# Merging two blocks, reworking a layer norm, and joining two halves of a row maximum on GpSimd

### What is the reference?

```python
xn = _layernorm(x, axis=-1)                       # (x - mean) / sqrt(var + 1e-5)
# attention: B, T, H, D = 4, 1024, 16, 8
q, k, v = jnp.split(xn @ W_qkv + b_qkv, 3, axis=-1)
bias = slopes[:, None, None] * jnp.minimum(idx[None, :] - idx[:, None], 0)
w = jax.nn.softmax(jnp.einsum('bhtd,bhsd->bhts', q, k) * scale + bias[None], axis=-1)
attn = (w @ v, heads put side by side) @ W_proj + b_proj
# feed-forward: F = 512, E = 8 experts of rank 16, top 2
top_v, top_i = jax.lax.top_k(softmax(xn @ gate_w.T + gate_b), 2)
for e in range(E):
    gate = (top_i == e).sum(-1) * top_v.sum(-1)
    h = relu(xn @ wi.T + bi + (xn @ lora_A[e].T) @ lora_B[e].T)
    out = out + gate[..., None] * (h @ wo.T + bo)
return x + attn + out
```

### Which lines change?

1. The norm: no centred copy is kept. The squares are taken by ScalarE from `x` with the negated mean as bias, the inverse root is refined by Newton steps on VectorE (from ScalarE's root for the first three groups, from an integer shift for the last two), and the normed tile is made on VectorE by one tensor_scalar for each tile, where GpSimd made it for a chunk. The groups are five in place of four. Two constants move from VectorE to ScalarE, and the order of the first chunks' work changes.
2. One block in place of two: each engine runs its feed-forward program and then its attention program, with semaphores between them (`wait_scores`, `wait_ring`, `wait_sums`). The last chunk's output product is put into the two empty weighing slots of unit 0, its sum on VectorE after the second step. The turn of unit 0's maxima moves into the last chunk's hidden layer. Five units in place of two stand ahead of the loop.
3. The join of the halves: VectorE's one `min` is dropped; GpSimd makes min(a, b) = b + min(a - b, 0) in three operations ahead of its five.

The core of the diff, without changes of indentation:

```diff
-MAX_LINKS = 5
+MAX_LINKS = 8
...
-    def join_halves(dve, t, v):
-        wait(dve, m_chain, number(t, v) * MAX_LINKS)
-        halves = negmax[:, slot_of(v)].rearrange("p j a h -> p a j h")
-        nc.vector.tensor_tensor(m_min[:, :, :], halves[:, :, :, 0], halves[:, :, :, 1], ALU.min).then_inc(m_ready, 1)
...
     def part_maxima(pool, t, v):
...
-        wait(pool, m_ready, u + 1)
+        halves = negmax[:, slot].rearrange("p j a h -> p a j h")
+        pool.wait_ge(half_used, (u + 1) * HALVES)
         wait(pool, mt_ready, u)
+        link(nc.gpsimd.tensor_tensor(m_min[:, :, :], halves[:, :, :, 0], halves[:, :, :, 1], ALU.subtract))
+        pool.sem_inc(m_settled, 1)
+        nc.gpsimd.tensor_scalar(m_rest[:, 0], m_min[:, :, :], 0.0, None, ALU.min).then_inc(m_chain, 1)
+        k[0] += 1
+        wait(pool, m_chain, u * MAX_LINKS + k[0])
+        link(nc.gpsimd.tensor_tensor(m_min[:, :, :], halves[:, :, :, 1], m_rest[:, 0], ALU.add))
         link(nc.gpsimd.tensor_tensor(m_parts[:, :, 0], m_min[:, :, :], nought[:, :, :], ALU.add))
...
# the norm
-            def centre(dve, k):
+            def means(dve, k):
...
-                nc.vector.tensor_tensor(
-                    xc[:, g, :], acc[:, g, :], mean[:, g].unsqueeze(2).to_broadcast([P, g.stop - g.start, C]),
-                    ALU.subtract).then_inc(s_xc, 1)
...
-                    nc.scalar.activation(heads_out[:, n % NT, n // NT * C:(n // NT + 1) * C], xc[:, n, :], ACT.Square,
-                                         accum_out=ssq[:, n:n + 1]).then_inc(s_ssq, 1)
+                    nc.scalar.activation(heads_out[:, n % NT, n // NT * C:(n // NT + 1) * C], acc[:, n, :], ACT.Square,
+                                         bias=negmean[:, n:n + 1], accum_out=ssq[:, n:n + 1]).then_inc(s_ssq, 1)
...
+            def newton(dve, k, done):
...
+            def normed(dve, n, tile):
+                return nc.vector.tensor_scalar(tile, acc[:, n, :], negmean[:, n:n + 1], rstd[:, n:n + 1], ALU.add,
+                                               ALU.mult)
...
-            def norm(c, par):
-                wait(pool, xt_ready, c - 1)
-                norms.wait(pool, min(c, 2) if isinstance(c, int) and c < CT else 3)
-                nc.gpsimd.tensor_tensor(
-                    xn[:, par], xc[:, bass.ds(c * CT, CT), :],
-                    rstd[:, bass.ds(c * CT, CT)].unsqueeze(2).to_broadcast([P, CT, C]), ALU.mult).then_inc(xn_ready, 1)
...
+        def norm(c, par):
+            wait(dve, xt_ready, c - 1)
+            norms.wait_rsqrt(dve, c if c < 2 else c // 2 + 1)
+            for n in range(CT):
+                last = norms.normed(dve, c * CT + n, xn[:, par, n])
+            last.then_inc(xn_ready, 1)
...
# VectorE's order ahead of the chunks
             norms.start_vector(dve)
+        norm(0, 0)
+        norms.variance(dve, 1)
+        norms.row_sums(dve, 2)
+        norms.invert_root(dve, 1)
+        norm(1, 1)
+        norms.means(dve, 2)
+        norms.scale_bias(dve)
             copy_products(0, 0)
             choose(0, 0)
-            copy_products(1, 1)
             norms.variance(dve, 2)
-            norms.refine(dve, 2)
+        copy_products(1, 1)
+        norms.invert_root(dve, 2)
+        norm(2, 0)
+        choose(1, 1)
             gate_sum(0, 0)
             split_qk(0, 0)
-            choose(1, 1)
-            split_qk(1, 1)
-            norms.row_sums(dve, 3)
-            norms.centre(dve, 3)
...
# TensorE's order ahead of the chunks
-            for c in range(2):
-                turn_x(c, c)
-                products(c, c)
+        turn_x(0, 0)
+        turn_x(1, 1)
+        products(0, 0)
+        products(1, 1)
+        norms.wait_back(pe)
+        shared_part(0, 0, 0)
+        shared_part(0, 0, 1)
             turn_masked(0)
...
# the seam
+            with nc.Block() as block:
...
+                @block.tensor
+                def _(pe):
+                    dense.pe(pe)
+                    attention.pe(pe)
...
+    def last_output(pe, tiles):
+        c = CHUNKS - 1
+        if 0 in tiles:
+            pe.wait_ge(hid_ready, (c + 1) * NF)
+        for n in tiles:
+            for f in range(NF):
+                last = nc.tensor.matmul(psum[:, LAST_Y_BANK, n * P:(n + 1) * P], hid[:, f, n * P:(n + 1) * P],
+                                        wo[:, f], start=(f == 0), stop=(f == NF - 1))
...
                         if i >= LAG:
                             weigh(t, v, i - LAG, 0)
-                        elif not start:
+                elif first(t, v):
+                    dense.last_output(pe, FIRST_SLOTS[i][0])
+                else:
                             weigh(t, v - 1, NT + i - LAG, 0)
...
# VectorE in attention
                         if target(t, v, i // CT):
                             ring_halves(t, v, i)
-                        if i == CT - 1 and not beyond(t, v + 1):
-                            dve.wait_ge(half_used, ring_count(t, v, 1, 0))
-                            steps.join_halves(dve, t, v + 1)
+                if i == LAG - 1 and first(t, v):
+                    dense.add_last_output(dve)
```

More of the change, by code:

```diff
@@ L30 @@
 BF16 = mybir.dt.bfloat16
+I32 = mybir.dt.int32
 ALU = mybir.AluOpType
@@ L91, in wait @@
     eng.wait_ge(sem, value)
[L94 to L103, removed]
 def build(nc, x, w_q, w_k, w_x, w_i, w_b, w_o, w_p, bias_rows, bias_cols, ident_in, iota_in,
@@ new lines, in rsqrt, with wait_rsqrt, scale_bias @@
+                for step in range(3):
+                    newton(dve, k, done + 3 + 3 * step)
+            def normed(dve, n, tile):
+                return nc.vector.tensor_scalar(tile, acc[:, n, :], negmean[:, n:n + 1], rstd[:, n:n + 1], ALU.add,
+                                               ALU.mult)
+            def wait_rsqrt(eng, k):
+                eng.wait_ge(s_chain, LN_ENDS[k])
+            def scale_bias(dve):
+                dve.wait_ge(s_front, 16 * FRONT_LOADS)
+                nc.vector.tensor_scalar(bqs[:, :], bcol[:, BQ:BQ + 1], SCALE, None, ALU.mult).then_inc(s_scaled, 1)
@@ L246, in wait_back, with wait_scaled, wait_doubled, wait_ident @@
                 eng.wait_ge(s_back, 16 * BACK_LOADS)
-            def wait_constants(eng):
-                eng.wait_ge(s_const, 4)
+            def wait_scaled(act):
+                act.wait_ge(s_scaled, 1)
+            def wait_doubled(act):
+                act.wait_ge(s_doubled, 1)
+            def wait_ident(pe):
+                pe.wait_ge(s_ident, 1)
             def blank_values(pool):
@@ L304, in build, with _ @@
             norms.blank_values = blank_values
-            norms.wait_constants = wait_constants
+            norms.wait_scaled, norms.wait_doubled, norms.wait_ident = wait_scaled, wait_doubled, wait_ident
             norms.wait_front, norms.wait_back = wait_front, wait_back
[L307 to L314, removed]
+            norms.row_sums, norms.means, norms.square = row_sums, means, square
+            norms.rsqrt, norms.normed, norms.wait_rsqrt = rsqrt, normed, wait_rsqrt
+            norms.variance, norms.root_of, norms.invert_root = variance, root_of, invert_root
+            norms.scale_bias, norms.make_constants = scale_bias, make_constants
+            dense = dense_programs(nc, tmp, sem, psum, acc, values, brow, bcol, ident, wq, wk, wx, wi, wb, wo, iota,
+                                   bqs, bo2, norms, q_parts, k_parts, steps)
+            attention = attention_programs(nc, tmp, sem, psum, values, heads_out, ident, ident_b, k_stage, q_stage,
+                                           v_stage, factor, acc, wp, out, steps, dense)
+            with nc.Block() as block:
+                @block.gpsimd
+                def _(pool):
+                    dense.pool(pool)
+                    attention.pool(pool)
+                @block.tensor
+                def _(pe):
+                    dense.pe(pe)
+                    attention.pe(pe)
+                @block.scalar
+                def _(act):
+                    dense.act(act)
+                    attention.act(act)
+                @block.vector
+                def _(dve):
+                    dense.dve(dve)
+                    attention.dve(dve)
+                @block.sync
+                def _(sp):
+                    dense.sp(sp)
+                    attention.sp(sp)
 class Steps:
@@ L574, in phase1 @@
     X_BANK = Y_BANK = 0
+    LAST_Y_BANK = 7
     MASK_BANKS = (3, 4)
     SWAPPED, SHIFTED = 12, 14
-    PICK = 18
-    def beyond(c):
-        return isinstance(c, int) and c >= CHUNKS
+    PICK, SUMS = 14, 4
     def early(c):
@@ new lines, in mask_bank, with x_bank, y_bank, pool_program @@
+        return HALF_BANKS[j] if c == 0 else MASK_BANKS[j]
+    def x_bank(c):
+        return HALF_BANKS[0] if c == 1 else X_BANK
+    def y_bank(c):
+        return LAST_Y_BANK if c == CHUNKS - 1 else Y_BANK
+    def pool_program(pool):
+        def residual(c):
+            tiles = acc[:, bass.ds(c * CT, CT), :]
```

(186 more changed lines are left out.)

1228 lines of the change are left out of this document (551 added, 677 removed).

### Where does the old version spend its time?

The page is one execution under the profiler, slowest core; times in us unless marked ns, Lnnn a source line. Parts: engine busy times, 40 slices in busy tenths (PEclk is TensorE's granted clock), DMA queues, the critical chain, the costliest instruction groups (busy, mean ns, idle before and its releaser), DMA issues.

```text
span 877.7 us, 25027 instructions
## 1 busy us (share of the span) xinstructions
PE 825.9 (94%) x8492; PEld 367.0 (42%) x8492; DVE 755.1 (86%) x1444; ACT 616.5 (70%) x808; POOL 328.9 (37%) x550
## 2 busy tenths in 40 slices
PE   3779999897999999999999799999999998999996
PEld 2445656344333434434444244334343442344454
DVE  5976566875999999999999799999999997999922
ACT  3655555223788778778787587787787885788873
POOL 2535555233333333333334234334333342333331
PEclk9979999997999999999999899999999998999999
DMA  5361322201111111111111111111111211111012
GB/s 170 94 183 55 101 77 73 72 1 40 40 40 42 40 39 38 39 48 52 54 38 38 41 40 40 39 38 38 39 39 55 56 43 41 35 46 40 3 38 60
DMA packets 42046, 46.19 MB, mean 53 GB/s; under 512 B 7516, under 2 KB 30812, under 8 KB 41992
## 3 DMA queue, kind: packets, MB, share of 16 engines
q1 hardware_dynamic: 41992, 45.43, 18.2%
HBM read 30.33 MB, written 14.68 MB: 51 GB/s over the span
## 4 chain that ended last, share of the span: by engine, by line
PE 71%; issue 2%; ACT 1%; DMA 0%; DVE 0%; SPq 0%; POOLq 0%; POOL 0%; ACTq 0%
PE psum L1181 32%; PE psum L405 20%; PE psum L1153 17%; PE psum L1217 1%; ACT probs L1286 1%; PE psum L1192 1%; PE psum L483 1%; PE psum L1204 0%; DMA q_stage<-m_rows 0%; DVE negmax L442 0%; SPq L452 0%; POOLq L1091 0%; POOL probs L1117 0%; DVE acc L1315 0%; ACT y_cols L1263 0%
## 5 line engine op out<-in xcount | busy, mean ns | idle before, releaser
L442 DVE TENSOR_REDUCE negmax<-psum 128x1 f32<-128x512 f32 x976 | 590.8, 681 | 20.5 <-PE psum L405 20.5
L1286 ACT ACTIVATE probs<-psum 128x1024 f32<-128x1024 f32 x512 | 498.0, 1022 | 145.0 <-PE psum L1153 145.0
L1117 POOL TENSOR_TENSOR probs<-probs,factor 128x256 f32<-128x256 f32 x256 | 187.0, 730 | 408.0 <-ACT probs L1286 407.9
L1181 PE MATMUL psum<-probs,v_stage 128*32 128x256 f32 x4096 | 327.6, 394 | 1.4 <-POOL probs L1117 0.9
L405 PE MATMUL psum<-k_stage,q_stage 63*128 63x128 bf16 (+7 forms) x1792 | 250.7, 292 | 4.0 <-DVE negmax L427 2.6
L1153 PE MATMUL psum<-q_stage,k_stage 63*128 63x128 bf16 (+7 forms) x1792 | 220.1, 291 | 13.1 <-issue 10.1
L405 PEld LDWEIGHTS psum<-k_stage,q_stage 63*128 63x128 bf16 (+1 forms) x1792 | 111.1, 94 | 163.7 <-issue 86.7
L1153 PEld LDWEIGHTS psum<-q_stage,k_stage 63*128 63x128 bf16 (+1 forms) x1792 | 81.1, 94 | 127.2 <-ACT probs L1286 87.3
L1181 PEld LDWEIGHTS psum<-probs,v_stage 128*32 128x32 f32 x4096 | 82.2, 108 | 118.7 <-issue 110.7
L627 POOL TENSOR_TENSOR hid<-relu 128x512 f32<-128x512 f32 x32 | 41.3, 1307 | 78.8 <-ACT relu L805 78.5
L801 ACT ACTIVATE relu<-psum,bcol 128x512 f32<-128x512 f32 x32 | 21.8, 685 | 56.3 <-PE psum L707 56.3
(11 more groups left out here) (96 smaller groups left out, 455.4 us busy)
## 6 DMA issues: line engine op xcount, KB each, us to landing
k_stage<-k_parts SPq DMA_DIRECT2D x64, 192.0 KB
q_parts<-parts SPq DMA_DIRECT2D x48, 128.0 KB, 2.3
k_parts<-parts SPq DMA_DIRECT2D x48, 128.0 KB, 2.3
q_stage<-q_parts SPq DMA_DIRECT2D x64, 96.0 KB
factor<-in_factors SPq DMA_DIRECT2D x32, 128.0 KB, 2.5
k_stage<-in_k_rows SPq DMA_DIRECT2D x64, 48.0 KB
out<-acc SPq DMA_DIRECT2D x8, 256.0 KB, 2.3
q_stage<-in_const_rows SPq DMA_DIRECT2D x64, 6.0 KB
```

Source lines behind the costliest of these rows:

```text
L442: nc.vector.tensor_reduce(negmax[:, slot_of(v), j, a, h:h + 1], psum[:, bank, :], AX_X, ALU.max, negate=True).then_inc(half_used, 1)
L1117: nc.gpsimd.tensor_tensor(tile, tile, factor[:, slot], ALU.mult).then_inc(d_ready, 1)
L1181: ins = nc.tensor.matmul(y_ps[g:g + VP, cols], v_stage[:, slot, i, a, :], probs[:, (2 * i + c) % PROBS, a, cols], start=(i == 0 and begins ...
L1286: nc.scalar.activation(probs[:, n % PROBS], psum[:, bank:bank + 2, :], ACT.Exp).then_inc(e_ready, 1)
```

### What were the times without the change?

| what | value |
|---|---|
| measured, median of 3 | 871.15 us (871.08 to 875.42) |
| the profiled execution, own time / span | 880.64 us / 877.7 us |
| TensorE (PE) busy | 825.9 us, 94% |
| VectorE (DVE) busy | 755.1 us, 86% |
| ScalarE (ACT) busy | 616.5 us, 70% |
| GpSimd (POOL) busy | 328.9 us, 37% |
| half maxima on VectorE in attention (L442) | 976 of 681 ns |
| feed-forward part, attention part | to about 213 us, from about 213 us |

### What happened to the run time?

Slower: a run takes 0.88% more time than it did.

The changed kernel takes 879.48 us (median of 20 runs, 875.52 to 880.8), the kernel before 874.16 us in the same comparison (median of 20, 863.38 to 881.88). The ratio is 1.0088, with a 95% interval of 1.0064 to 1.0112: about 0.9% slower. Some executions of the kernel before are slow ones, its profiled one among them; the ratios here leave them out and so are not the ratios of the medians. 854 us was forecast.

What follows compares the result with a forecast made beforehand. Three stretches with different limits: TensorE waiting for the norm, the seam's parts, product and barrier, and attention's maxima chain with VectorE nearly full. 871 - 9 - 10 + 2 = 854 us, range 843 to 864.

Steps and rivals of the forecast that it cites:

- the start: Kernel start, TensorE waiting for the norm: 9 us gained, half-clock stretch behind that wait included, some loss to normed tiles allowed.
- the seam: Last maxima to unit 0, 11.4 us: one block lets the output product fall into unit 0's empty slots; 10 us gained.
- a shorter first chain: At the start: the new norm drops the centring pass and GpSimd's pass from the first chain, about 2 us.
- TensorE's 6.40 us wait for VectorE's copies of chunk 2: At the start: VectorE sheds constants and the large centring ahead of chunk 2, so most of the wait should go.
- some loss to the added normed tiles: At the start: a loss, given no size of its own, allowed for within the 9 us gain.
- The units: Attention: GpSimd's three more links, 0.9 us, just use up the 0.92 us slack; 2 us lost over the units.
- The rival that VectorE sets the pace: Attention: if VectorE alone set the pace, the dropped join would give 6 to 9 us; no separate chance given.
- The way to a slower kernel that was named: Attention: GpSimd's three operations cost twice its others, 31 units each start 0.9 us later, 880 us; chance of slower 0.05.

### Why was the prediction wrong?

The main cause: in three of the chunks behind the start, what VectorE has to do between its copies of a chunk's products and TensorE's next turn (the transposing of a normed chunk) became longer than what TensorE does meanwhile, and TensorE waited 5.91, 5.56 and 5.56 us for normed tiles. Two of these waits stand behind the late Newton chains (the steps on VectorE that make the inverse root for the last two groups of tiles), which the new norm put into VectorE's queue there and which GpSimd's 512-column operations hold up. The first stands behind VectorE's split of chunk 1 into its three parts, which the new order of the first chunks had moved there; this is read from the trace, as no run put that split back. From the hidden layer of chunk 1 to that of chunk 7 the kernel took 149.0 us instead of 124.8, 24.2 us more, which is more than the 15.4 us that the start and the seam had won. With the normed tiles of chunks 3 to 7 back on GpSimd, and the late chains moved to where VectorE is idle, the kernel took 860.5 us instead of 879.5 (0.990 of the kernel before instead of 1.009), and one wait of 4.84 us was left, the first.

- **The start, put at 9 us** (2 us from a shorter first chain, most of TensorE's 6.40 us wait for VectorE's copies of chunk 2, and the lower clock behind it). The number was met, partly by luck: the hidden layer of chunk 1 begins at 49.3 us instead of 58.6. The wait did go, but the first chain gave 1.2 us, gone again by the turn of chunk 2, and the wait went at a time when, besides the large centring, the split of chunk 1 no longer stood ahead of those copies. It stood behind them, where TensorE waited 5.91 us for the next turn. By the hidden layer of chunk 2, 1.8 us were left of the 9.3.
- **The step that failed: the chunks after the start.** The prediction spoke of "some loss to the added normed tiles" inside the start's 9 us and gave the chunks behind it nothing; it cost 24.2 us. The rows it read were those of the first 60 us, where TensorE waits. In the stretch behind them TensorE was busy all the time before (20.00 us of the 20 from 60 to 80 us, against 14.09 after), and VectorE only 10 to 13.5 us in 20; that looked like room. It was no room, for two reasons that the runs show. First, VectorE's work between two points of TensorE is a chain: it copies a chunk's products out of PSUM, picks, splits, adds an output and now norms, and only then can the turn start. With the norm put ahead of the split, the waits did not go away but moved to the sum of the output (17.0 to 12.9 us in all, 871.4 us). Second, VectorE's operations there are longer than their own work: with GpSimd's sums and maskings cut to a quarter of their columns, and VectorE's program untouched, the three waits fell from 17.0 to 3.8 us and the kernel took 857.9 us. It was not the normed tiles alone that cost: chunks 3 and 5, where VectorE made four of them and no Newton chain, took 19.3 us, as before, and chunks 2 and 4, with a chain of 6.3 us ahead of the tiles, 26.9 and 27.7. No run moved the chains or the tiles by themselves.
- **What a wait costs besides itself.** The three waits are 17.0 of the 24.2 us. Behind a wait TensorE ran at the lower of its two clocks (the four turns 1.12 us instead of 0.60), and the way to the next hidden layer took 10.15, 10.52 and 11.30 us instead of 8.70, 5.9 us more together.
- **The seam, put at 10 us.** The mechanism was right and the size was off. From the hidden layer of chunk 7 to unit 0 it is 11.0 us shorter, but unit 0 takes 5.0 us more up to its turn of maxima, so 6.1 us are left (11.04 less 4.95). The output product takes about 4.4 us of TensorE in unit 0 (its rows there are 1.16, 2.05 and 1.16 us long), and the first weighing waits 2.23 us for VectorE's sum of it; the prediction had taken these slots as empty and put only 1.4 us against the 11.4 that went.
- **The units, put at a loss of 2 us** (the chain of the maxima on GpSimd just uses up its slack). Right in direction and mechanism, too small. The three operations on GpSimd take 1.05 us, the slack ahead of TensorE's turn was 0.92 us, and TensorE waits about 0.45 us at each turn. From the first turn of maxima to the last it is 3.4 us more than before, stalls taken off, 1.0 us of it in the last unit alone (19.72 us instead of 18.69). With the join back on VectorE the kernel took 872.2 us instead of 879.5, and with the norm off VectorE's way as well 855.8 instead of 860.5: 5 to 7 us. The rival that VectorE sets the pace, so that dropping its join would give 6 to 9 us, is out: with the join dropped, VectorE waits for TensorE at the turn instead (0.49 us in the unit at 399 us).
- **The way to a slower kernel that was named** was GpSimd's chain alone, at 0.9 us a unit. It isn't what happened; the operations took 1.05 us, not twice the 0.9 reckoned, and a unit of the loop lost about 0.1 us (19.96 against 19.87 us with the join back). No rival was given for the chunks, where the loss came.

The terms as measured, from a span before of 865.1 us (877.7 less two stalls of TensorE, 12.6 us together, which only that trace holds): less 9.3 and 6.1, plus 24.2, plus 4.3 in the units and the end, is 878.2 us, the span after. By the measured times the loss is 5 to 8 us and not 13; where the rest lies, the traces don't show.

The Trainium skill has the holding-up on its page "SBUF — State Buffer", section "Who interferes with whom": VectorE and GpSimd share a pair of SBUF ports under an exclusive lock, which an operation of VectorE with two SBUF inputs contends for with a GpSimd operation that reads SBUF, and for which a copy, cast or tensor_scalar in a two-port mode contends with GpSimd too. This case's trace agrees: the chain's operations with two SBUF inputs went from 0.17 to about 1.2 us beside GpSimd's 1.25 us ones, the tensor_scalar of four normed tiles from 1.11 to 3.04 us, and with GpSimd's operations cut short the links took 0.17 us and the four tiles behind them 1.35.

### What carries over to other kernels?

An engine that is half idle has no room as such: look at what it does between the point where another engine feeds it and the point where that engine needs it back, and add new work up there, with durations as they are beside the other engines. Work moved between VectorE and GpSimd should be priced with the operations that will run beside it, and a chain of small dependent operations suffers most: here a link of 0.17 us took 1.2 us, about the length of the GpSimd operation beside it. A wait that goes because work was moved behind it can come back at the next point: 9.3 us won at one hidden layer were 1.8 us at the next. When work is taken off a nearly full engine, ask whether the chain that it goes to has the slack: here it had 0.92 us and got 1.05.

### What did the hardware show that was not expected?

A dependent VectorE operation on 128 x 8 elements took 0.17 us alone and up to 1.23 us beside a GpSimd tensor_tensor of 128 x 512, which takes about 1.25 us. The held links end within 0.1 us of GpSimd's operations (89.32 and 90.53 us against 89.29 and 90.51). So it is the length of GpSimd's operation, and not VectorE's work, that sets the time of such a link. Not every operation was held: a reduction of 128 x 1024 elements took 1.21 us both beside GpSimd (113.71 us) and without it (65.92 us), and a reciprocal of 128 x 4 took 0.18 us beside GpSimd (109.84 us).

On GpSimd a link of the maxima chain starts 0.30 us after the one before it; the first of the three added ones took 0.42 us to the next start (395.94 to 396.36), with a separate semaphore increment between them; that the increment is the reason was not tested.
